# Where the first program part ends: after x and the QKV weights, or after all weight transfers

## The chip, the cores and the metric

The kernel runs on 1 core of one Trainium2 chip. The metric is the device time of one execution in microseconds (us); the time before is 1220.2 us, the median of 3 runs (1217.58 to 1220.44). Times inside the kernel come from one profiled execution of it; they are counted from the start of its span.

## The reference, cut to what matters

One decoder block over x, 2048 tokens of 256 numbers, with a context of 1601 tokens. All three stages add to x; the routed experts are the larger part of the last. What the change touches is the head of the first stage.

```
x = x + self_attention(layernorm(x); W_qkv, b_qkv, W_out, b_out)     # 1 head of 256, softmax over 2048
x = x + cross_attention(layernorm(x), ctx; Wq, Wk, Wv, Wo)           # 16 heads of 16, causal
x = x + ffn(layernorm(x); 1 shared expert, 8 routed, top 2, router_w)

qkv = x @ W_qkv + b_qkv;   q, k, v = split(qkv)
attn = softmax(q @ k.T / 16);   out = (attn @ v) @ W_out + b_out
```

## The kernel before, in words

The kernel is a sequence of program parts (`nc.Block()`). Inside a part each engine has its own stream and the streams meet only at semaphores. At the end of a part stands a barrier over all five engines: none begins the next part before every one has finished its own instructions of this one. For SyncE (SP), which issues the transfers, "finished" means that it has issued them, not that they have landed.

Part 1 (in `build`, from L1594) has two streams. SP issues 14 transfers: x in four pieces of 4 tiles (L1600), W_qkv (L1601), the bias of q and k (`b_qk`, L1602), the bias of v and the output bias, each repeated over the 128 partitions (`b_rows`, L1604 and L1606), W_out (L1608), the four cross-attention weights (L1610) and the router's weights (L1611). GpSimd fills two identity matrices and some constants. VectorE, ScalarE and TensorE have nothing in this part.

Part 2 is `qkv_phase`. x is taken in four chunks of 512 tokens (index c). For each chunk VectorE computes the layernorm statistics (`stats` L110, `mv` L113, `var_eps` L115), GpSimd the power -1/2 (L123), VectorE the normalised rows `xn` (L130), TensorE transposes them into `p_t` (L241), ScalarE casts `p_t` to its high bfloat16 part (L217) and VectorE forms the low part (L179). TensorE then makes 24 products for q and k (`p_qk`, L254) and 24 for v (`p_v`, L263), and ScalarE and VectorE write each result as a high and a low part (L225 and L230, L168 and L174). The weights are split in the same way, once: ScalarE casts `w_qkv` (L220), and VectorE forms the rest (L192).

The order is written out by hand. VectorE does statistics 0, statistics 1, rows 0, the low part of the weights, the low part of chunk 0, statistics 2, rows 1, statistics 3, rows 2, rows 3, and only then, after a wait for all of `s_w`, the low parts of the results. GpSimd does the four powers and then adds the output bias to x, chunk by chunk (L208). ScalarE's first instruction of its own waits for `s_w` at 64, which is W_qkv and the three bias transfers together:

```
a.wait_ge(m.s_w, 16 * m.EARLY)          # EARLY = 4: w_qkv, b_qk, two of b_rows
a.copy(whl[:, 0], m.w_qkv[:]).then_inc(s_wh, 1)
```

VectorE's statistics of chunk c wait for x's piece c (`s_x[c]`). SP issues the four pieces of the context in this part (L157, L159) and then waits for `s_later`, the six weights that later parts use.

Of the kernel before, what the change touches and what calls it, by code (L numbers as in the profile page):

```python
# [15 lines left out]
P = 128  # L16
D = 256
# [113 lines left out]
                        m.mv[:, t, 0:1], m.rstd[:, t:t + 1], ALU.subtract, ALU.mult).then_inc(s_xn, 1)  # L131


def qkv_phase(nc, m, qk, vv):

    with ExitStack() as st:
# [12 lines left out]
        with nc.Block() as block:  # L151
            @block.sync
            def _(sp):

                assert (NC - 1) * TPC == NTC - 1
                for c in range(NC - 1):
                    sp.dma_start(m.ctx_sb[:, c].rearrange("p (t d) -> p t d", d=D),  # L157
                                 m.ctx_in[0, c * CH:(c + 1) * CH].rearrange("(t p) d -> p t d", p=P)).then_inc(m.s_cx[c], 16)
                sp.dma_start(m.ctx_sb[0:CTX_LAST, NC - 1, 0:D], m.ctx_in[0, S_CTX - CTX_LAST:S_CTX, :]  # L159
                             ).then_inc(m.s_cx[NC - 1], 16)  # L160
                sp.wait_ge(m.s_later, 16 * m.LATER)
# [1365 lines left out]
def build(nc, x, ctx_in, W_qkv, b_qkv, W_out, b_out, WqT, WkT, WvT, WoT,  # L1527
          shared_up, shared_down, routed_up, routed_down, router_w, out):
    with ExitStack() as top:
        def sb(name, shape, dt=F32, st=top):  # L1530
            return st.enter_context(nc.sbuf_tensor(name, shape, dt))

        def pb(name, shape, dt=F32, st=top):
            return st.enter_context(nc.psum_tensor(name, shape, dt))

        def sem(name, st=top):
            return st.enter_context(nc.semaphore(name))

        def dram(name, shape, dt):
            return nc.dram_tensor(name, shape, dt, kind="Internal").ap()  # L1540

        w_img = dram("w_img", [E + 1, P, WCOLS], BF16)
        q2_parts = dram("q2_parts", [3, HEADS, DK, T], BF16)
        k2_parts = dram("k2_parts", [3, HEADS, DK, T], BF16)
        neg_rows = dram("neg_rows", [NG * NC, 2, GH * TPC, P], BF16)
        x_slots = dram("x_slots", [SLOTS, 2 * D], BF16)
        y_slots = dram("y_slots", [ROUTED * RB, D], F32)

        x_res = sb("x_res", [P, NT * D])
        ident = sb("ident", [P, P])  # L1550
        identb = sb("identb", [P, P], BF16)
        w_rt = sb("w_rt", [P, KC, E])
        stats = sb("stats", [P, NT, 6])
        mv = sb("mv", [P, NT, 2])
        var_eps = sb("var_eps", [P, NT])
        neg_half = sb("neg_half", [P, NT])
        rstd = sb("rstd", [P, NT])

        xhl = sb("xhl", [P, NT, 2, D], BF16)
        w_shared = sb("w_shared", [P, WCOLS], BF16)  # L1560
        s_ws = sem("shared_weights_in")

        ctx_sb = xhl[:].rearrange("p t r d -> p (t r d)").bitcast(F32).rearrange("p (c n) -> p c n", c=NC)
        s_cx = [sem(f"ctx_in{c}") for c in range(NC)]
        logits_bank = top.enter_context(ExitStack())

        att = top.enter_context(ExitStack())
        w_x = sb("w_x", [P, 4, KC, D], F32, att)

        sa = top.enter_context(ExitStack())  # L1570
        w_qkv = sb("w_qkv", [P, KC, 3 * D], F32, sa)
        w_out = sb("w_out", [P, KC, D], F32, sa)
        b_rows = sb("b_rows", [P, 2 * D], F32, sa)
        b_qk = sb("b_qk", [P, 2 * KC], F32, sa)

        m = Shared()
        m.sb, m.pb, m.sem, m.x_res, m.ident = sb, pb, sem, x_res, ident
        m.identb, m.b_rows, m.b_qk, m.w_qkv = identb, b_rows, b_qk, w_qkv
        m.w_out, m.w_x, m.w_rt, m.stats, m.mv = w_out, w_x, w_rt, stats, mv
        m.var_eps, m.neg_half, m.rstd, m.w_img, m.q2_parts = var_eps, neg_half, rstd, w_img, q2_parts  # L1580
        m.k2_parts, m.neg_rows, m.x_slots, m.y_slots, m.ctx_in = k2_parts, neg_rows, x_slots, y_slots, ctx_in
        m.ctx_sb, m.s_cx = ctx_sb, s_cx
        m.xhl, m.w_shared, m.s_ws, m.logits_bank = xhl, w_shared, s_ws, logits_bank
        m.shared_up, m.shared_down, m.routed_up, m.routed_down, m.out = shared_up, shared_down, routed_up, routed_down, out

        m.s_x = [sem(f"x_in{c}") for c in range(NC)]
        m.s_w, m.s_later = sem("qkv_weights_in"), sem("later_inputs_in")
        m.EARLY, m.LATER = 4, 6  # L1590
        with ExitStack() as st:
            s_fill = sem("filled", st)
            s_sel = sem("selected", st)
            with nc.Block() as block:  # L1594
                @block.sync
                def _(sp):
                    xv = x.rearrange("a (t p) d -> p (a t) d", p=P)
                    xr = x_res[:].rearrange("p (t d) -> p t d", d=D)
                    for c in range(NC):
                        sp.dma_start(xr[:, TPC * c:TPC * (c + 1), :], xv[:, TPC * c:TPC * (c + 1), :]).then_inc(m.s_x[c], 16)  # L1600
                    sp.dma_start(w_qkv[:], W_qkv.rearrange("(k p) n -> p k n", p=P)).then_inc(m.s_w, 16)  # L1601
                    sp.dma_start(b_qk[:], b_qkv[0:2 * D].rearrange("(m p) -> p m", p=P),  # L1602
                                 allow_slow_non_contiguous=True).then_inc(m.s_w, 16)
                    sp.dma_start(b_rows[:, 0:D], b_qkv[2 * D:3 * D].rearrange("(a n) -> a n", a=1).to_broadcast([P, D])  # L1604
                                 ).then_inc(m.s_w, 16)
                    sp.dma_start(b_rows[:, D:2 * D], b_out.rearrange("(a n) -> a n", a=1).to_broadcast([P, D])  # L1606
                                 ).then_inc(m.s_w, 16)
                    sp.dma_start(w_out[:], W_out.rearrange("(k p) n -> p k n", p=P)).then_inc(m.s_later, 16)  # L1608
                    for n, w in enumerate((WqT, WkT, WvT, WoT)):
                        sp.dma_start(w_x[:, n], w.rearrange("(k p) n -> p k n", p=P)).then_inc(m.s_later, 16)  # L1610
                    sp.dma_start(w_rt[:], router_w.rearrange("(k p) n -> p k n", p=P)).then_inc(m.s_later, 16)  # L1611

                @block.gpsimd
                def _(g):
                    g.memset(ident[:], 0.0).then_inc(s_fill, 1)
                    g.memset(identb[:], 0.0).then_inc(s_fill, 1)
                    g.memset(neg_half[:], -0.5)
                    g.memset(ctx_sb[:, NC - 1], 0.0)
                    g.wait_ge(s_fill, 2)
                    for eye in (ident, identb):  # L1620
                        g.affine_select(out=eye[:], in_=eye[:], compare_op=ALU.not_equal, fill=1.0, base=0,
                                        pattern=[[-1, P]], channel_multiplier=1).then_inc(s_sel, 1)

        qk = [sb(f"qk{r}", [P, 2 * KC, T], BF16, sa) for r in range(2)]
        vv = [sb(f"vv{r}", [P, NT * D], BF16, sa) for r in range(2)]
        qkv_phase(nc, m, qk, vv)
        self_attention_phase(nc, m, qk, vv)
        sa.close()
        with ExitStack() as xa:
            ctx2 = sb("ctx2", [P, NT, HEADS * DK], F32, xa)  # L1630
            v2 = sb("v2", [P, NTC, HEADS, DK + 1], F32, xa)

            m.qs = sb("qs", [STACK + 2, 2, GH * T], BF16, xa)
            m.ks = sb("ks", [STACK + 2, 2, GH * KT], BF16, xa)
            m.mask = sb("mask", [P, P], BF16, xa)
            m.parts = sb("parts", [P, 2, 3, KC, CH], BF16, xa)
            m.s_parts = [sem(f"parts_stored{r}", xa) for r in range(2)]
            m.s_stack = [sem(f"stacks_in{r}", xa) for r in range(2)]
            m.s_tail = sem("first_group_tail_in", xa)
            cross_projection_phase(nc, m, v2)  # L1640
            cross_attention_phase(nc, m, v2, ctx2)

            m.p_lg = pb("p_lg", [P, 2 * NT + 1, E], F32, logits_bank)
            output_and_router_phase(nc, m, ctx2)
        att.close()
        experts_phase(nc, m)
# [23 lines left out]
```

## Time and profile before

| | us |
|---|---|
| median of 3 runs | 1220.2 (1217.58 to 1220.44) |
| the profiled execution | 1218.35 |
| its span | 1216.5 |
| around the span | 1.85 |
| PE busy | 1110.0 (91%) |
| DVE busy | 763.1 (63%) |
| ACT busy | 478.2 (39%) |
| POOL busy | 306.3 (25%) |

The profile names the engines PE (TensorE), PEld (its weight loads), DVE (VectorE), ACT (ScalarE), POOL (GpSimd) and SP (SyncE). A "q" behind the name (SPq, PEq) is the engine's sequencer, which issues transfers, waits and branches. L254 is line 254 of the kernel before. The granted clock of TensorE is a share of its full 2.4 GHz; 0.50 is 1.2 GHz. The share of busy time is an average over the whole span; the change lies in its first 20 us.

### The profile page before, as it was taken

How to read it: one execution, taken by the hardware profiler on the slowest of the kernel's cores; microseconds unless marked ns; L12 is line 12 of the kernel's file. 1: busy time of each engine (PE TensorE's matmuls, PEld its weight loads, DVE VectorE, ACT ScalarE, POOL GpSimd, SP SyncE). 2: the span in 40 equal slices, each digit the busy share in tenths (PEclk: the TensorE clock that was granted, in tenths of full speed). 3: DMA queues.
4: the chain of work that ended last, by engine and by line, in shares of the span. 5: the costliest groups of instructions: out<-in, count | busy, mean ns of one | idle time of the engine just before them, and what ended most of it. 6: DMA issues, size and time to landing. Idle time of an engine off the chain costs nothing. (4 is left out here: it accounts for less than half of the span.)

```text
span 1216.5 us, 22468 instructions
## 1 busy us (share of the span) xinstructions
PE 1110.0 (91%) x8285; PEld 698.6 (57%) x8286; DVE 763.1 (63%) x1506; ACT 478.2 (39%) x664; POOL 306.3 (25%) x192
## 2 busy tenths in 40 slices
PE   3789999998859999999999999988999999999992
PEld 1456777676522333334333333267988888888881
DVE  5645544555849988888888887047645444444454
ACT  2333443343321566666666666833112211221120
POOL 2208999920400100100010010023630000000046
PEclk9899999999976999999999999987999999999996
DMA  6056777710283500610250000013951111111124
GB/s 201 1 198 208 240 243 244 239 69 2 100 177 52 68 2 2 75 21 2 35 62 2 1 2 1 1 69 148 425 183 51 44 51 43 52 44 51 36 83 143
DMA packets 59516, 111.70 MB, mean 92 GB/s; under 512 B 6013, under 2 KB 47934, under 8 KB 55998
## 3 DMA queue, kind: packets, MB, share of 16 engines
q1 hardware_dynamic: 56382, 102.46, 29.4%
q0 software_dynamic: 3072, 8.39, 2.1%
q8 instruction: 42, 0.69, 0.2%
q14 instruction: 20, 0.16, 0.0%
HBM read 66.40 MB, written 44.43 MB: 91 GB/s over the span
## 5 line engine op out<-in xcount | busy, mean ns | idle before, releaser
L868 DVE TENSOR_REDUCE mx_part<-p_ring 128x1 f32<-128x512 f32 (+4 forms) x640 | 333.8, 578 | 49.7 <-PE p_ring L784 31.8
L839 ACT ACTIVATE pw<-p_st 128x1024 f32<-128x1024 f32 (+4 forms) x296 | 258.0, 919 | 165.6 <-PE p_st L755 164.8
L784 PE MATMUL p_ring<-ks,qs 96*128 96x512 bf16 (+4 forms) x640 | 201.1, 355 | 22.5 <-DMA qs<-q_parts 13.8
L784 PEld LDWEIGHTS p_ring<-ks,qs 96*128 96x128 bf16 x640 | 58.9, 98 | 190.6 <-DVE mx_part L868 138.7
L755 PE MATMUL p_st<-qs,ks 98*128 98x512 bf16 (+4 forms) x592 | 158.5, 355 | 1.6 <-ACT pw L839 0.9
L772 PE MATMUL p_acc<-pw,vg 128*32 128x512 f32 (+4 forms) x1184 | 142.4, 553 | 2.5 <-POOL pw L854 2.0
L1433 ACT ACTIVATE h<-p_h 128x1024 f32<-128x1024 f32 x52 | 53.2, 1023 | 230.8 <-PE p_h L1047 230.8
L854 POOL TENSOR_SCALAR_AFFINE_SELECT pw<-pw 128x512 f32<-128x512 f32 (+1 forms) x52 | 33.0, 634 | 402.4 <-ACT pw L839 402.4
L1047 PE MATMUL p_h<-xT,w_sb 128*128 128x256 bf16 x1104 | 124.6, 273 | 1.4 <-DVE xT L1445 0.4
L1060 PE MATMUL p_y<-w_sb,xhl 128*128 x1104 | 124.3, 273 | 0.0
L1047 PEld LDWEIGHTS p_h<-xT,w_sb 128*128 x1104 | 106.8, 98 | 16.9 <-issue 4.0
L1060 PEld LDWEIGHTS p_y<-w_sb,xhl 128*128 128x128 bf16 x1104 | 106.9, 98 | 12.2
L1358 POOL DMA_INDIRECT w_sb<-y_slots,slot_idx x32 | 32.4, 1013 | 281.5 <-DMA y_slots<-ysb 272.1
L333 PE MATMUL p_o<-vv,ppT 128*128 128x256 bf16 x768 | 94.5, 273 | 2.8 <-DVE ppT L398 2.6
L1453 DVE CAST xhl<-h 128x1024 bf16<-128x1024 f32 x52 | 36.2, 696 | 91.0 <-ACT h L1433 91.0
L312 PE MATMUL p_s<-qk 128*128 128x512 bf16 x384 | 88.0, 379 | 4.6 <-ACTq L440 2.7
L496 POOL TENSOR_TENSOR whl<-w,zeros 128x2048 bf16<-128x2048 f32 x18 | 81.4, 4520 | 23.9 <-DMA w<-in_L_ffn_routed_up 23.9
L333 PEld LDWEIGHTS p_o<-vv,ppT 128*128 128x128 bf16 x768 | 73.6, 98 | 15.4 <-DVE ppT L398 7.5
L755 PEld LDWEIGHTS p_st<-qs,ks 98*128 98x128 bf16 (+1 forms) x592 | 52.5, 99 | 51.3 <-ACT pw L839 17.8
L452 ACT CAST ppT<-p_pt 128x512 bf16<-128x512 f32 x64 | 37.5, 585 | 107.8 <-PE p_pt L322 105.7
L498 POOL TENSOR_TENSOR whl<-w,whl 128x2048 bf16<-128x2048 f32 x18 | 73.3, 4072 | 1.4
L398 DVE TENSOR_TENSOR ppT<-p_pt,ppT 128x512 bf16<-128x512 f32 x64 | 44.3, 692 | 41.6 <-ACT ppT L452 41.3
(158 smaller groups left out, 1291.7 us busy)
## 6 DMA issues: line engine op xcount, KB each, us to landing
w_img<-whl SPq DMA_DIRECT2D x18, 1024.0 KB, 4.9
w_sb<-w_img SPq DMA_DIRECT2D x8, 2048.0 KB, 25.1
w<-in_L_ffn_routed_up SPq DMA_DIRECT2D x8, 1024.0 KB, 6.9
w<-in_L_ffn_routed_down SPq DMA_DIRECT2D x8, 1024.0 KB, 7.5
xb<-x_slots SPq DMA_DIRECT2D x26, 256.0 KB, 2.7
x_slots<-zeros SPq DMA_DIRECT2D x23, 256.0 KB, 3.3
y_slots<-ysb SPq DMA_DIRECT2D x23, 256.0 KB, 2.2
ks<-k_parts SPq DMA_DIRECT2D x24, 208.0 KB, 7.8
```

The source lines that it names most:

```text
L312: last = pe.matmul(p_s[:, c, :], qk[a][:, k, ds(i * P, P)], qk[b][:, KC + k, c * CH:(c + 1) * CH], start=(n == 0), stop=(n == 3 * KC - 1))
L333: last = pe.matmul(p_o[:], ppT[:, g, a, b * P:(b + 1) * P], vv[w][:, kt * D:(kt + 1) * D], start=(kt == 0 and n == 0), stop=(kt == NT - 1 ...
L496: g.tensor_tensor(whl[:, r, 0, :], w32[:, r, :], zeros[:], ALU.add).then_inc(s_wh, 1)
L498: g.tensor_tensor(whl[:, r, 1, :], w32[:, r, :], whl[:, r, 0, :], ALU.subtract).then_inc(s_wlo, 1)
L755: last = pe.matmul(p_st[0:keys[j], pair, h, off:CH], ks[:, g % 2, hh * KT + j * P:hh * KT + j * P + keys[j]], qs[:, g % 2, hh * T + c * CH ...
L772: last = pe.matmul(p_acc[32 * hh:32 * hh + 32, off:CH], vg[0:keys[j], g % 2, j, hh, :], pw[0:keys[j], n % PRING, hh, off:CH], start=(j == ...
L784: last = pe.matmul(bank[:, 0:w], qs[0:STACK, g % 2, h * T + i * P:h * T + (i + 1) * P], ks[0:STACK, g % 2, h * KT + k0:h * KT + k0 + w], s ...
L839: a.activation(pw[0:keys[j], n % PRING, 2 * pair:2 * pair + 2, off:CH], p_st[0:keys[j], pair, :, off:CH], ACT.Exp, scale=1.0 / 4.0).then_i ...
L868: v.reduce_max(mx_part[:, h * TPC + i % TPC, k0 // CH:k0 // CH + 1], bank[:, 0:w], AX_X).then_inc(s_taken, 1)
L1047: last = pe.matmul(p_h[:, f * rows:(f + 1) * rows], w[:, ds(w0 + UP + (wp * KC + k) * F + f * P, P)], xT[:, (xp * KC + k) * rows:(xp * KC ...
L1060: last = pe.matmul(p_y[:, a, 0:D], hT[:, hp, f * rows + a * P:f * rows + (a + 1) * P], w[:, ds(w0 + DOWN + (wp * NF + f) * D, D)], start=( ...
L1433: a.activation(h32[:, half], p_h[:, half], ACT.Gelu).then_inc(s_ge, 1)
```

## The change

The transfers stay the same and in the same order on SP. The nine from `b_qk` to `w_rt` move from the end of part 1 to the head of SP's stream in part 2, ahead of the context's pieces. `qkv_phase` gets the tensors as an argument more.

```diff
+                b_qkv, b_out, W_out, w_cross, router_w = weights
+                sp.dma_start(m.b_qk[:], b_qkv[0:2 * D].rearrange("(m p) -> p m", p=P),
+                             allow_slow_non_contiguous=True).then_inc(m.s_w, 16)
+                for n, row in enumerate((b_qkv[2 * D:3 * D], b_out)):
+                    sp.dma_start(m.b_rows[:, n * D:(n + 1) * D], row.rearrange("(a n) -> a n", a=1).to_broadcast([P, D])
+                                 ).then_inc(m.s_w, 16)
+                sp.dma_start(m.w_out[:], W_out.rearrange("(k p) n -> p k n", p=P)).then_inc(m.s_later, 16)
+                for n, w in enumerate(w_cross):
+                    sp.dma_start(m.w_x[:, n], w.rearrange("(k p) n -> p k n", p=P)).then_inc(m.s_later, 16)
+                sp.dma_start(m.w_rt[:], router_w.rearrange("(k p) n -> p k n", p=P)).then_inc(m.s_later, 16)
 
                 assert (NC - 1) * TPC == NTC - 1
                 for c in range(NC - 1):
@@
                     sp.dma_start(w_qkv[:], W_qkv.rearrange("(k p) n -> p k n", p=P)).then_inc(m.s_w, 16)
-                    sp.dma_start(b_qk[:], b_qkv[0:2 * D].rearrange("(m p) -> p m", p=P),
-                                 allow_slow_non_contiguous=True).then_inc(m.s_w, 16)
-                    sp.dma_start(b_rows[:, 0:D], b_qkv[2 * D:3 * D].rearrange("(a n) -> a n", a=1).to_broadcast([P, D])
-                                 ).then_inc(m.s_w, 16)
-                    sp.dma_start(b_rows[:, D:2 * D], b_out.rearrange("(a n) -> a n", a=1).to_broadcast([P, D])
-                                 ).then_inc(m.s_w, 16)
-                    sp.dma_start(w_out[:], W_out.rearrange("(k p) n -> p k n", p=P)).then_inc(m.s_later, 16)
-                    for n, w in enumerate((WqT, WkT, WvT, WoT)):
-                        sp.dma_start(w_x[:, n], w.rearrange("(k p) n -> p k n", p=P)).then_inc(m.s_later, 16)
-                    sp.dma_start(w_rt[:], router_w.rearrange("(k p) n -> p k n", p=P)).then_inc(m.s_later, 16)
```

SP's stream at the program's start, before; the two branches at L1594 and L152 are the end of part 1 and the entry of part 2, with the barrier between them:

```order
2 L1601 DMA w_qkv<-in_L_attn_W_qkv 128x2x768
3 L1602 DMA b_qk<-in_L_attn_b_qkv 128x4x1
4 L1604 DMA b_rows<-in_L_attn_b_qkv 128x256
5 L1606 DMA b_rows<-in_L_attn_b_out 128x256
6 L1608 DMA w_out<-in_L_attn_W_out 128x2x256
7 L1610 DMA w_x<-in_L_xattn_Wq 128x2x256
8 L1610 DMA w_x<-in_L_xattn_Wk 128x2x256
9 L1610 DMA w_x<-in_L_xattn_Wv 128x2x256
10 L1610 DMA w_x<-in_L_xattn_Wo 128x2x256
11 L1611 DMA w_rt<-in_L_ffn_router_w 128x2x8
12 L1594 UNCONDITIONAL_BRANCH
13 L152 UNCONDITIONAL_BRANCH
```

The same stretch of SP now:

```order
2 L1612 DMA w_qkv<-in_L_attn_W_qkv 128x2x768
3 L1605 UNCONDITIONAL_BRANCH
4 L152 UNCONDITIONAL_BRANCH
5 L156 DMA b_qk<-in_L_attn_b_qkv 128x4x1
6 L159 DMA b_rows<-in_L_attn_b_qkv 128x256
7 L159 DMA b_rows<-in_L_attn_b_out 128x256
8 L161 DMA w_out<-in_L_attn_W_out 128x2x256
9 L163 DMA w_x<-in_L_xattn_Wq 128x2x256
10 L163 DMA w_x<-in_L_xattn_Wk 128x2x256
11 L163 DMA w_x<-in_L_xattn_Wv 128x2x256
12 L163 DMA w_x<-in_L_xattn_Wo 128x2x256
13 L164 DMA w_rt<-in_L_ffn_router_w 128x2x8
```

The two branches with the barrier have moved ahead of the nine transfers; among themselves the transfers stand as they stood. On the other engines the instructions and their order are the same.

## Rows read from the trace of the kernel before

**Rows 1.** Who waited for whom, 0 to 40 us: total, times, longest, in us.

```profile
DVE stats L110 <- PEq L1594: 12.7, 1, 12.7
ACT L220 <- PEq L1594: 12.6, 1, 12.6
PE p_qk L254 <- DVE xnT L179: 9.5, 2, 7.1
```

**Rows 2.** Order of time, 0 to 13 us: start, duration in us, engine, line, operation.

```profile
0.80 2.09 SPq L1600 DMA_DIRECT2D x_res<-in_x  x4
...
2.93 0.68 SPq L1601 DMA_DIRECT2D w_qkv<-in_L_attn_W_qkv  x1
3.66 0.59 SPq L1602 DMA_DIRECT2D b_qk<-in_L_attn_b_qkv  x1
4.29 1.40 SPq L1604 DMA_DIRECT2D b_rows<-in_L_attn_b_qkv  x1
5.74 0.43 SPq L1606 DMA_DIRECT2D b_rows<-in_L_attn_b_out  x1
...
11.76 0.47 SPq L1611 DMA_DIRECT2D w_rt<-in_L_ffn_router_w  x1
12.63 2.34 SPq L157 DMA_DIRECT2D xhl<-in_ctx  x3
12.63 1.28 ACT L220 ACT_TABLE_LOAD   x1 [12.63 <-PEq L1594]
12.67 1.41 DVE L110 BATCH_NORM_STATS2 stats<-x_res 128x6 f32<-128x256 f32 x4 [12.67 <-PEq L1594]
```

**Rows 3.** Transfers, 0 to 29 us: the queue; issues with KB each, us to landing.

```profile
q1 hardware_dynamic: 6494, 6.11, 68.8%
...
w_qkv<-in_L_attn_W_qkv SPq DMA_DIRECT2D x1, 768.0 KB, 8.5
...
b_rows<-in_L_attn_b_out SPq DMA_DIRECT2D x1, 128.0 KB, 7.8
```

**Rows 4.** Tile x_res: us from issue to landing of its four transfers.

```profile
DMA to landing us min/median/max: 4.0/5.5/6.9
```

**Rows 5.** Order of time, 13.9 to 24 us.

```profile
13.92 1.47 ACT L220 CAST w_qkv_hl<-w_qkv 128x1536 bf16<-128x1536 f32 x1
...
16.26 1.38 DVE L130 TENSOR_SCALAR xn<-x_res,mv,rstd 128x256 f32<-128x256 f32 x4
...
17.55 1.75 DVE L192 TENSOR_TENSOR w_qkv_hl<-w_qkv,w_qkv_hl 128x1536 bf16<-128x1536 f32 x1
...
17.69 1.97 PE L241 MATMUL p_t<-ident,xn 128*128 128x128 f32 x8 [17.69 <-DVE xn L130]
19.69 1.01 ACT L217 CAST xnT<-p_t 128x1024 bf16<-128x1024 f32 x1 [4.30 <-PE p_t L241]
20.74 1.23 DVE L179 TENSOR_TENSOR xnT<-p_t,xnT 128x1024 bf16<-128x1024 f32 x1 [1.44 <-ACT xnT L217]
21.88 1.39 DVE L110 BATCH_NORM_STATS2 stats<-x_res 128x6 f32<-128x256 f32 x4
...
22.11 3.19 PE L254 MATMUL p_qk<-xnT,w_qkv_hl 128*128 128x512 bf16 x8 [2.45 <-DVE xnT L179]
```

**Rows 6.** Order of time, 26 to 57 us.

```profile
26.75 8.76 DVE L130 TENSOR_SCALAR xn<-x_res,mv,rstd 128x256 f32<-128x256 f32 x8
...
27.99 7.04 POOL L208 TENSOR_TENSOR x_res<-x_res,b_rows 128x1024 f32<-128x1024 f32 x3
...
35.43 2.71 DVE L168 SCALAR_TENSOR_TENSOR qk<-p_qk,b_qk,qk 128x512 bf16<-128x512 f32 x4
...
39.34 8.26 PE L254 MATMUL p_qk<-xnT,w_qkv_hl 128*128 128x512 bf16 x24 [7.09 <-DVE xnT L179]
...
50.93 5.34 PE L254 MATMUL p_qk<-xnT,w_qkv_hl 128*128 128x512 bf16 x24
```

**Rows 7.** Busy time by engine in a stretch; the number behind POOL is the granted clock.

```profile
35.00:39.00 4.00, 0.00 (x0) 0.00 (x0) 4.00 (x7) 0.00 (x0) 2.38 (x2) 0.50 0.00 0
```

More of the change, by code:

```diff
@@ L131, in layernorm_rows, with qkv_phase @@
                         m.mv[:, t, 0:1], m.rstd[:, t:t + 1], ALU.subtract, ALU.mult).then_inc(s_xn, 1)
-def qkv_phase(nc, m, qk, vv):
+def qkv_phase(nc, m, qk, vv, weights):
     with ExitStack() as st:
@@ L1625, in build @@
         vv = [sb(f"vv{r}", [P, NT * D], BF16, sa) for r in range(2)]
-        qkv_phase(nc, m, qk, vv)
+        qkv_phase(nc, m, qk, vv, (b_qkv, b_out, W_out, (WqT, WkT, WvT, WoT), router_w))
         self_attention_phase(nc, m, qk, vv)
```

## Prediction

> **What bounds the kernel now.** I read three views, and only for the first 60 us, since nothing behind part 2 is touched.
>
> First, who waited for whom. VectorE and ScalarE each stand for 12.6 to 12.7 us until PE's sequencer leaves part 1: nobody computes before that [rows 1]. The order of time shows what keeps the barrier shut. SP issues transfers from 0.80 until 11.76 + 0.47 = 12.23, and 0.40 later, at 12.63, part 2 begins on SP and ScalarE, at 12.67 on VectorE [rows 2]. SP is done with W_qkv at 2.93 + 0.68 = 3.61; the 8.6 us after that belong to the nine transfers that move.
>
> Second, where the data is meanwhile. x's four pieces land 4.0 to 6.9 us after their issue [rows 4]. The first is there at 0.80 + 4.0 = 4.8. The last was issued a little before 2.89, at about 2.4, and lands at about 9.3. Equal pieces on one queue, so 1.5 apart: 4.8, 6.3, 7.8, 9.3. W_qkv lands at 2.93 + 8.5 = 11.4, and the output bias, the last of the four transfers in `s_w`, at 5.74 + 7.8 = 13.5 [rows 2, 3]. So the layernorm could start some 8 us earlier than it does; the weights' cast could not, because ScalarE waits there for all four of `s_w`. In the kernel before this wait is hidden: the activation table loads from 12.63 to 13.91, and the cast starts at 13.92 [rows 2, 5].
>
> Third, the chain from the barrier to the first product: statistics, rows of chunk 0 at 16.26, transposes 17.69 to 19.66, ScalarE's copy 19.69 to 20.70, VectorE's low part 20.74 to 21.97, the first product at 22.11, while VectorE goes on with statistics 2 at 21.88 [rows 5]. From there VectorE sets the pace. It is busy without a break past 35.43, where the first low part of a result begins, eight rows taking 8.76 us beside GpSimd's bias additions; TensorE waits 7.09 us for it and starts chunk 1 at 39.34 [rows 6]. What moves VectorE's statistics 2 moves the rest of the program.
>
> **The change part by part.**
>
> The transfers. Their order on SP is unchanged. b_qk is now issued at 3.61 + 0.40 = 4.01 in place of 3.66, so everything moved is issued 0.35 later. I expect this not to be seen in the landings. The output bias is issued 5.74 + 0.35 = 6.1, and at that time x is still landing (to 9.3) and W_qkv comes behind it (11.4): it has to queue for over 5 us in any case. Bounds for its landing: late, 13.5 + 0.35 = 13.9; early, with W_qkv itself at 11.4. I take 13.5, because queue, bytes ahead and order are the same. The three others of `s_w` are ahead of it. The six of `s_later` and the context's pieces are wanted only at the end of part 2, tens of microseconds later; a shift of 0.35 costs nothing there.
>
> The barrier. Part 2 begins at 4.0 in place of 12.6. GpSimd's fills are the only other work of part 1 and are no bound: its first power waits for VectorE anyway. Now the chain, by the durations of the rows:
>
> - VectorE starts statistics 0 when x's first piece is there, 4.9. From its start to rows 0 it took 16.26 - 12.67 = 3.59, so rows 0 run at 8.5 to 9.9 (the second piece, 6.3, is there before statistics 1 at 6.7). The transposes began 17.69 - 12.67 = 5.02 after it: 9.9 to 11.9. All this now lies under the wait for the weights.
> - ScalarE loads its table at 4.0, under the same wait, and stands until 13.54. With 0.05 to wake (PE to ScalarE takes 0.03 in [rows 5], ScalarE to VectorE 0.04): cast 13.59 to 15.06. Its copy of `p_t` follows, 15.1 to 16.1.
> - VectorE forms the weights' low part after the cast: 15.10 to 16.85. Before, it stood beside the transposes, at 17.55, where TensorE's way was the longer one. Here it is exposed: 1.75 us that were hidden are now on the path.
> - Chunk 0's low part follows at 16.85 in place of 20.74, statistics 2 at 17.99 in place of 21.88, the first product at 22.11 - 20.74 + 16.85 = 18.2.
>
> The gain is 20.74 - 16.85 = 3.9 us. So of the 8.6 us by which the barrier comes earlier, 4.7 go to the wait for the last bias and to the weights' low part behind it. With the bounds of the landing the gain is 3.5 (at 13.9) to 6.0 (at 11.4; the transposes, done at 11.9, and the copy still fit under the cast and the low part).
>
> What stands behind statistics 2 keeps its order and its partners. GpSimd's bias additions come after the fourth power, so they meet the same rows on VectorE as before and cost the same; I count nothing for them. TensorE has slack in chunk 0. It is the one that waits at 39.34.
>
> TensorE's clock. In 35 to 39 the granted clock is 0.50 after TensorE had stood since 39.34 - 7.09 = 32.25 [rows 7], and the 24 products of chunk 1 take 8.26 us, where the same 24 of chunk 2, at 50.93, take 5.34 [rows 6]. The change lets TensorE stand just as long in the same place, but the moments at which the clock falls and rises need not keep their place in the program. Bounds: all 24 at the full clock, 2.9 less; all at the lower one, 3 x 3.19 = 9.6 by the eight products at 22.11 [rows 5], 1.3 more. I take no change.
>
> The sum: 1218.35 - 3.9 = 1214.5 against the profiled execution's own time. That execution lies 1.85 under the median of the three runs, and the four times spread over 2.9 us. From the median it would be 1220.2 - 3.9 = 1216.3. The result will be a median too, so I stay near the second and say 1216.0.
>
> **The rivals.**
>
> *The new part's code is not there* (the one that ends slower). Part 2 is entered at 4.0, while the transfer engines are full of x. If an engine had to fetch instructions there, and the fetch queued like data, it would take what a transfer issued in that minute takes, about 8 us. SP would go on at 12.0, issue b_qk, b_rows and the output bias in 0.59 + 1.40 + 0.43 [rows 2], and with at least the 4.0 us of x's first piece [rows 4] the bias would land at 18.5. The first product would be at 18.5 + 4.7 = 23.2, 1.1 later than before: 1218.35 + 1.1 = 1219.5, or 1221.3 from the median. It decides as soon as SP's entry is held up by 7 us. Against it: in the first 29 us the transfers' view lists one queue only, the data's, so that no instruction packet went by even around the barrier at 12.2 [rows 3]; the engines passed it in 0.40. The Trainium skill speaks against the change here: Runtime: NRT & Kernel Launch, section Instruction fetch mechanics, says that a taken branch to a page outside the window the sequencer holds forces a fetch by DMA before execution goes on. No row shows how far the window reaches. By that rule with a miss the time would be this rival's, without one the forecast's.
>
> *The gain is there and the clock eats it.* By 39.34 TensorE is 3.9 earlier, but the low clock lasts longer in chunk 1 (+1.3, its bound) and once more by as much at a later stand of TensorE. 1220.2 - 3.9 + 2.6 = 1218.9. For it: the four known times differ by 2.9 with nothing changed. Against it: it is as likely to fall the other way.
>
> *More than forecast.* The biases land nearer to W_qkv, or chunk 1 finds the full clock: 1220.2 - 6.0 = 1214.2 by the one, 1216.3 - 2.9 = 1213.4 by the other. For it: the profile before had a nearly whole low stretch in chunk 1. Against the first: the order on the queue is untouched.
>
> **How the numbers follow.** Forecast 66%, code not there 6%, clock eats it 16%, more 12%. The likeliest gives 1216.0; its own range, with landing bounds and the spread of runs, is 1214.0 to 1218.0. For 8 in 10 I reach over parts of the rivals on both sides: 1213.0 to 1219.0. A measurement of this kernel tells about 0.3% from no change, 3.7 us, so faster means under 1216.5. The forecast sits close to that line: of its 66 I give 48 to faster, with the 12 of "more" that is 0.60. The code rival's own times, up to 1221.3, are slower than before but under the 1223.9 from which slower would be told; a longer stall than the 8 us would be over it. I give that and a stray run 0.04. Same takes the remaining 0.36.
>
> **What would show it.** In the profile of the changed kernel: SP's b_qk issued at about 4.0; VectorE's statistics 0 at 4.9 and not at 4.0; transposes over by 12; the table load near 4; the cast at 13.6 (this is the step that the rest hangs on); the weights' low part right behind it at 15.1; the first product at 18.2; the start of chunk 1 at 35.4, and the following stage 3.9 earlier than its place before. Wrong it would be if the output bias lands at another time than 13.5, if an instruction queue shows up in the first 10 us, or if VectorE is held at another place between 18 and 35.

## The result, and the profile after

The changed kernel takes 1214.15 us in the median of nine runs (1212.05 to 1217.78), the kernel before 1218.82 in nine runs beside them (1216.93 to 1221.76). The ratio is 0.9962, with a 95% interval of 0.9947 to 0.9978: 4.6 us less, by the interval 2.7 to 6.5. The profiled execution took 1214.42 us with a span of 1212.6, 3.9 less than the 1216.5 before. The forecast was 1216.0.

Who waited for whom in the first 40 us of the changed kernel (total, times, longest, in us), the answer to [rows 1]:

```profile
ACT w_qkv_hl L231 <- DMA b_rows<-in_L_attn_b_out: 7.9, 1, 7.9
...
DVE w_qkv_hl L203 <- ACT w_qkv_hl L231: 4.9, 1, 4.9
DVE stats L110 <- DMA x_res<-in_x: 4.8, 1, 4.8
ACT L231 <- PEq L1605: 4.0, 1, 4.0
```

The one wait for the end of part 1 has become two kinds of wait for data. VectorE waits 4.8 us, from the start of the span, for x's first piece, and ScalarE, after 4.0 us of barrier and its table load, waits 7.9 us for the output bias, the last transfer in `s_w`; VectorE then stands 4.9 us for ScalarE's cast. The order of time of the changed kernel (start, duration, engine, line, operation), against [rows 2, 5, 6]:

```profile
2.93 0.66 SPq L1612 DMA_DIRECT2D w_qkv<-in_L_attn_W_qkv  x1
3.99 0.37 SPq L156 DMA_DIRECT2D b_qk<-in_L_attn_b_qkv  x1
3.99 1.28 ACT L231 ACT_TABLE_LOAD   x1 [3.99 <-PEq L1605]
...
4.83 1.41 DVE L110 BATCH_NORM_STATS2 stats<-x_res 128x6 f32<-128x256 f32 x4 [4.83 <-DMA x_res<-in_x]
5.72 0.42 SPq L159 DMA_DIRECT2D b_rows<-in_L_attn_b_out  x1
...
8.41 1.38 DVE L130 TENSOR_SCALAR xn<-x_res,mv,rstd 128x256 f32<-128x256 f32 x4
...
9.85 1.97 PE L252 MATMUL p_t<-ident,xn 128*128 128x128 f32 x8 [9.85 <-DVE xn L130]
...
13.21 1.47 ACT L231 CAST w_qkv_hl<-w_qkv 128x1536 bf16<-128x1536 f32 x1 [7.94 <-DMA b_rows<-in_L_attn_b_out]
...
14.72 1.76 DVE L203 TENSOR_TENSOR w_qkv_hl<-w_qkv,w_qkv_hl 128x1536 bf16<-128x1536 f32 x1 [4.93 <-ACT w_qkv_hl L231]
16.39 1.22 DVE L190 TENSOR_TENSOR xnT<-p_t,xnT 128x1024 bf16<-128x1024 f32 x1
17.53 1.40 DVE L110 BATCH_NORM_STATS2 stats<-x_res 128x6 f32<-128x256 f32 x4
...
17.76 7.33 PE L265 MATMUL p_qk<-xnT,w_qkv_hl 128*128 128x512 bf16 x24 [5.94 <-DVE xnT L190]
...
22.40 8.78 DVE L130 TENSOR_SCALAR xn<-x_res,mv,rstd 128x256 f32<-128x256 f32 x8
...
23.64 7.06 POOL L219 TENSOR_TENSOR x_res<-x_res,b_rows 128x1024 f32<-128x1024 f32 x3
...
31.10 2.71 DVE L179 SCALAR_TENSOR_TENSOR qk<-p_qk,b_qk,qk 128x512 bf16<-128x512 f32 x4
...
34.99 0.13 PEld L265 LDWEIGHTS p_qk<-xnT,w_qkv_hl 128*128 128x128 bf16 x2 [6.70 <-DVE xnT L190]
35.40 6.86 PE L265 MATMUL p_qk<-xnT,w_qkv_hl 128*128 128x512 bf16 x23 [6.82 <-DVE xnT L190]
```

b_qk goes out at 3.99, the layernorm of chunk 0 and its transposes are over at 9.85 + 1.97 = 11.8, and then no computing engine does anything until the cast at 13.21. Behind it stands the chain of the prediction: the weights' low part at 14.72, chunk 0's low part at 16.39, the first product at 17.76 where it was at 22.11. VectorE's eight rows beside GpSimd's additions take 8.78 us as before, and its first low part of a result starts at 31.10 where it was at 35.43. TensorE's row at 35.40 lacks one of the 24 products of chunk 1; their weights are loaded from 34.99 on, and that is where chunk 1 starts, 4.35 us before its old 39.34. So the opening is worth 4.35 us in this pair of executions.

### The profile page after: what moved, and what is told of

Read it like the earlier page. It is cut to its first block and busy times, and to the rows that moved or that the text cites. A ratio compares the mean times of both kernels' runs of the same rounds, so it can differ in the third digit from the quotient of the medians.

```text
span 1212.6 us, 22450 instructions
## 1 busy us (share of the span) xinstructions
PE 1111.1 (92%) x8267; PEld 699.0 (58%) x8286; DVE 763.4 (63%) x1506; ACT 478.1 (39%) x664; POOL 307.5 (25%) x192
## 5 line engine op out<-in xcount | busy, mean ns | idle before, releaser
L795 PE MATMUL p_ring<-ks,qs 96*128 96x512 bf16 (+4 forms) x640 | 201.0, 355 | 21.8 <-DMA qs<-q_parts 13.2
L1058 PEld LDWEIGHTS p_h<-xT,w_sb 128*128 x1104 | 107.0, 98 | 16.7 <-issue 4.0
```

The lines of the kernel that those rows point to most:

```text
L795: last = pe.matmul(bank[:, 0:w], qs[0:STACK, g % 2, h * T + i * P:h * T + (i + 1) * P], ks[0:STACK, g % 2, h * KT + k0:h * KT + k0 + w], s ...
L1058: last = pe.matmul(p_h[:, f * rows:(f + 1) * rows], w[:, ds(w0 + UP + (wp * KC + k) * F + f * P, P)], xT[:, (xp * KC + k) * rows:(xp * KC ...
```

## Experiments

Nine kernels were run. The first group asks what the changed opening waits for, the second what else stands in it. The "first product" is the first of TensorE's for q and k, the "first low part" VectorE's first of a result of chunk 0. These three columns are us from the start of the span in one profiled execution each. Each ratio is to executions of the kernel before that were taken beside that kernel; their medians were 1218.9 for e1 to e4, 1218.4 for e5 to e8 and 1220.5 for e9.

| kernel | cast of W_qkv starts | first product | first low part | median us | ratio to before, 95% interval |
|---|---|---|---|---|---|
| before | 13.92 | 22.11 | 35.43 | 1218.82 | 1 |
| changed | 13.21 | 17.76 | 31.10 | 1214.15 | 0.9962, 0.9947 to 0.9978 |
| e1, wait split | 11.51 | 16.06 | 29.39 | 1214.59 | 0.9951, 0.9931 to 0.9972 |
| e2, before, wait split | 13.45 | 21.63 | 34.96 | 1218.74 | 0.9994, 0.9980 to 1.0009 |
| e3, biases in part 1 | 12.69 | 17.23 | 30.57 | 1214.81 | 0.9967, 0.9953 to 0.9981 |
| e4, last bias later | 17.19 | 21.73 | 35.05 | 1219.15 | 0.9995, 0.9981 to 1.0008 |
| e5, W_qkv third | 8.31 | 14.34 | 27.68 | 1212.14 | 0.9948, 0.9929 to 0.9968 |
| e6, additions late | 12.73 | 17.27 | 24.66 | 1207.93 | 0.9906, 0.9882 to 0.9930 |
| e7, before, additions late | 12.96 | 21.15 | 28.53 | 1210.47 | 0.9928, 0.9907 to 0.9948 |
| e8, changed with e5 and e6 | 8.26 | 14.26 | 21.64 | 1203.56 | 0.9886, 0.9866 to 0.9906 |
| e9, TensorE kept busy | 13.29 | 17.84 | 31.15 | 1215.55 | 0.9967, 0.9948 to 0.9985 |

**e1: ScalarE's cast waits for W_qkv alone.** In the changed kernel.

```diff
-                a.wait_ge(m.s_w, 16 * m.EARLY)            # 4: w_qkv and three bias transfers
+                a.wait_ge(m.s_wq, 16)                     # w_qkv alone, a semaphore of its own
                 a.copy(whl[:, 0], m.w_qkv[:]).then_inc(s_wh, 1)
                 copy_xnT(0)
+                a.wait_ge(m.s_w, 16 * m.EARLY)            # 3: the biases
```

> Edit on the changed kernel: W_qkv gets a semaphore of its own, ScalarE's cast waits for it alone, and the wait for the three biases stands behind the first copy of the transposed rows. Theory A (in the changed kernel the last bias holds the cast: it starts at 13.21 us, though W_qkv is there at 2.93 + 8.5 = 11.4): the cast starts at 11.5, the weights' low part at 13.0, the first product at 16.0 in place of 17.76; the whole is 1.7 us shorter, about 1212.5. Theory B (the clock and the spread of runs made the gain, the bias is beside the point): the first product stays within 0.3 of 17.76 and the time at about 1214.

The order of time and the waits of e1:

```profile
11.51 1.47 ACT L231 CAST w_qkv_hl<-w_qkv 128x1536 bf16<-128x1536 f32 x1 [6.22 <-DMA w_qkv<-in_L_attn_W_qkv]
...
13.02 1.76 DVE L203 TENSOR_TENSOR w_qkv_hl<-w_qkv,w_qkv_hl 128x1536 bf16<-128x1536 f32 x1 [3.22 <-ACT w_qkv_hl L231]
...
16.06 7.48 PE L266 MATMUL p_qk<-xnT,w_qkv_hl 128*128 128x512 bf16 x24 [4.23 <-DVE xnT L190]
```

The cast's own row names the transfer that released it, W_qkv, at 11.51, and the first product follows at 16.06, 1.7 earlier. The opening behaves as theory A says. The time does not show it: 1214.59, and its interval covers the changed kernel's ratio. In the profiled executions TensorE begins the scores of the next stage at 63.33 in e1 and 64.88 in the changed kernel, 1.55 apart, and the cross attention's at 355.6 and 356.0, 0.4 apart. The opening's 1.7 us are there at 63 and mostly gone at 356; where they go is read at the end of the next section. This profiled execution was also the slowest of the five of e1, which run from 1209.14 to 1215.25.

**e2: the same split in the kernel before.**

> The same split of the wait on the kernel before. Theory A (there the barrier at 12.6 and the table load to 13.91 hold the cast, not the bias at 13.5, and the cast is not on the path at all): cast at 13.92, first product at 22.1, time as before within 0.1%. Theory B (the wait for the biases costs by itself): the first product comes 1 to 2 us earlier.

No change: ratio 0.9994. The cast starts right behind the table load, which begins at the barrier. The barrier itself fell at 12.15 in this execution, 0.5 earlier than in that of [rows 2], because SP's issue of the last cross-attention weight took 2.20 us in place of 2.68; all stages up to the first product are earlier by just that. So the split gains nothing as long as the barrier holds.

**e3: the three biases back in part 1, only the six later weights moved.** The barrier falls at 6.6.

> Edit on the changed kernel: the three bias transfers go back into the first part, only the six later weights stay at the head of the second. The barrier then falls at about 6.6 us in place of 4.0. Theory A (the last bias sets the cast at 13.2 whatever the barrier does, while the layernorm of chunk 0 has some us to spare): rows of chunk 0 at 10.2 to 11.6, transposes until 13.6, first product within 0.3 of 17.76, time as the changed kernel's. Theory B (each us of the barrier counts): first product at about 20.3, time 2.5 us longer, about 1216.7.

The order of time of e3:

```profile
6.62 1.28 ACT L226 ACT_TABLE_LOAD   x1 [6.62 <-PEq L1600]
6.67 1.41 DVE L110 BATCH_NORM_STATS2 stats<-x_res 128x6 f32<-128x256 f32 x4 [6.67 <-PEq L1600]
...
11.69 1.97 PE L247 MATMUL p_t<-ident,xn 128*128 128x128 f32 x8 [11.69 <-DVE xn L130]
12.69 1.47 ACT L226 CAST w_qkv_hl<-w_qkv 128x1536 bf16<-128x1536 f32 x1 [4.78 <-DMA b_rows<-in_L_attn_b_out]
...
17.23 8.26 PE L260 MATMUL p_qk<-xnT,w_qkv_hl 128*128 128x512 bf16 x24 [3.58 <-DVE xnT L185]
```

The barrier comes 2.6 us later than in the changed kernel, everything up to the transposes 1.8 us later (11.69 against 9.85), and the first product is not late at all: 17.23, since the bias landed 0.5 earlier in this execution (the forecast was within 0.3 of 17.76). Ratio 0.9967. The six transfers behind the biases are what had to leave part 1; whether the biases leave it too does not matter.

**e4: the output bias behind the other weights.**

> Edit on the changed kernel: the output bias is issued behind the router's weights, the last of the weights, so it lands with them at about 17.5 us; the barrier stays at 4.0. Theory A: the cast waits for it, starts at about 17.6, the first product comes at about 22.1 as in the kernel before, and the whole gain is gone: 1218.5. Theory B (the earlier barrier is the gain): first product at 17.8, time as the changed kernel's, about 1214.

The order of time of e4:

```profile
4.02 1.28 ACT L233 ACT_TABLE_LOAD   x1 [4.02 <-PEq L1607]
...
9.86 1.97 PE L254 MATMUL p_t<-ident,xn 128*128 128x128 f32 x8 [9.86 <-DVE xn L130]
11.37 0.53 SPq L159 DMA_DIRECT2D b_rows<-in_L_attn_b_out  x1
...
17.19 1.47 ACT L233 CAST w_qkv_hl<-w_qkv 128x1536 bf16<-128x1536 f32 x1 [11.88 <-DMA b_rows<-in_L_attn_b_out]
...
21.73 6.84 PE L267 MATMUL p_qk<-xnT,w_qkv_hl 128*128 128x512 bf16 x24 [9.90 <-DVE xnT L192]
```

The barrier is at 4.0 and the transposes at 9.86, as in the changed kernel, and the whole gain is gone: first product 21.73, ratio 0.9995. One late transfer of 128 KB on the semaphore of the first weights costs as much as the closed barrier did. e3 and e4 together leave no room for the rival in which each microsecond of barrier counts.

**e5: W_qkv issued third, with the split of e1.**

```diff
                     for c in range(NC):
+                        if c == 2:
+                            sp.dma_start(w_qkv[:], W_qkv.rearrange("(k p) n -> p k n", p=P)).then_inc(m.s_wq, 16)
                         sp.dma_start(xr[:, TPC * c:TPC * (c + 1), :], xv[:, TPC * c:TPC * (c + 1), :]).then_inc(m.s_x[c], 16)
-                    sp.dma_start(w_qkv[:], W_qkv.rearrange("(k p) n -> p k n", p=P)).then_inc(m.s_wq, 16)
```

> Edit on the kernel of e1: W_qkv is issued third, behind two pieces of x and ahead of the other two. Theory A (after e1 the landing of W_qkv at 11.4 holds the cast, and the landing follows the bytes ahead on the queue): W_qkv lands at about 8.6, the cast runs from 8.7, and now the transposes until 11.8 are the longer way; the first product comes at about 14.3, 3.5 us before the changed kernel's 17.76; time about 1210.7. Theory B (the landing depends on the queue as a whole): cast within 1 us of e1's 11.5 and first product near 16.

The cast starts at 8.31 and the first product at 14.34, 3.4 before the changed kernel's: the landing follows the bytes ahead of it. Now the cast is over before the transposes, and ScalarE's copy waits 2.14 us for these. The time is 1212.14; that is better than before, and its interval does not part it from the changed kernel.

**e6: GpSimd's additions of the output bias wait for all rows of the layernorm.** The prediction took it that VectorE's eight rows at 8.76 us would stay as they are. This asks why they take that long.

```diff
                 g.wait_ge(m.s_w, 16 * m.EARLY)
+                g.wait_ge(s_xn, NC * TPC)
                 for c in range(NC):
```

> Edit on the changed kernel, one wait more: GpSimd's four additions of the output bias wait until VectorE has written all rows of the layernorm. Theory A (the additions hold VectorE's rows back: 8 rows take 8.78 us beside them, 4 rows alone 1.38): the 8 rows take about 2.8 us, chunk 1 starts on TensorE at about 29.4 in place of 34.99, TensorE stands so briefly that its clock does not fall, and the time is 5.6 to 7.5 us shorter, about 1207.5. Theory B (something else in VectorE's stream is slow there, or the additions are as much in the way of the low parts behind): 8 rows still take over 6 us, or the low parts grow by what the rows lose; time within 1.5 us of 1214.

The order of time of e6:

```profile
17.27 6.99 PE L266 MATMUL p_qk<-xnT,w_qkv_hl 128*128 128x512 bf16 x24 [5.46 <-DVE xnT L190]
...
21.91 2.83 DVE L130 TENSOR_SCALAR xn<-x_res,mv,rstd 128x256 f32<-128x256 f32 x8
...
24.66 2.72 DVE L179 SCALAR_TENSOR_TENSOR qk<-p_qk,b_qk,qk 128x512 bf16<-128x512 f32 x4
...
24.88 9.27 POOL L220 TENSOR_TENSOR x_res<-x_res,b_rows 128x1024 f32<-128x1024 f32 x4 [1.55 <-issue]
...
28.79 5.13 PE L266 MATMUL p_qk<-xnT,w_qkv_hl 128*128 128x512 bf16 x23 [1.04 <-DVE xnT L190]
```

The eight rows take 2.83 us in place of 8.78. The duration of one (ns, min/median/max) tells how, for the eight in the changed kernel and then for all that e6 has at this line:

```profile
L130 DVE TENSOR_SCALAR xn<-x_res,mv,rstd x8: 399/408/2436, 22.4 to 30.8; 128x256 f32<-128x256 f32 x8
```

```profile
L130 DVE TENSOR_SCALAR xn<-x_res,mv,rstd x32: 401/407/413, 8.4 to 317.8; 128x256 f32<-128x256 f32 x32
L130 DVE TENSOR_SCALAR rows<-x_res,mv,rstd x16: 402/408/2521, 803.6 to 818.3; 128x256 f32<-128x256 f32 x16
```

Beside the additions most rows still take 0.41 us, and the longest 2.44: about as long as one of GpSimd's additions (7.06 us for three). Of the 32 rows `xn` in e6 none is over 0.41. The 16 `rows` of a later stage do reach 2.52, and there one addition of GpSimd still stands beside eight of them:

```profile
813.79 4.94 DVE L130 TENSOR_SCALAR rows<-x_res,mv,rstd 128x256 f32<-128x256 f32 x8
...
815.25 2.36 POOL L1022 TENSOR_TENSOR x_res<-x_res,rows 128x1024 f32<-128x1024 f32 x1
```

Eight rows take 2.83 us beside no addition, 4.94 beside one of 2.36 and 8.78 beside three. So a row isn't slowed a little, it waits an addition out; three such rows make the 6 us. The Trainium skill (SBUF — State Buffer, section SBUF: two separate sides) describes a pair of ports that GpSimd shares with VectorE, when the latter works in a two-port mode or reads two inputs from SBUF: whichever instruction starts first has the pair to its end, and "the other fully blocks". These durations agree with it; that the ports are the reason no run here shows.

The additions take as long as before (9.27 us for four, where three took 7.06 and the fourth 2.34), now all beside low parts that read PSUM, and the first four of those are not slowed: 2.72 against 2.71, which had one addition beside them. TensorE stands 1.04 us before chunk 1 in place of some 7, its clock does not fall there, and its products run at the full rate (5.13 for 23). Ratio 0.9906; the median is 6.2 us under the changed kernel's.

**e7: the same wait in the kernel before.**

> The same wait added to the kernel before. If the two costs are independent (the opening sets when VectorE's statistics 2 begin, the additions what follows), this gains as much here as in e6, 5.6 to 7.5 us on the kernel before, about 1212; the first product stays at about 21.6 to 22.1. If the additions only hurt because of the earlier opening, no gain: 1219.

Ratio 0.9928, the median 7.9 us under the 1218.37 of the runs beside it. The first product is at 21.15, earlier than forecast, because SP's issue of the last cross-attention weight took 1.74 us here and the barrier fell at 11.66. The stretch from the first product to the first low part is 7.38 us here and 7.39 in e6, where it was 13.3 in both kernels without the wait: the two costs are independent, and the second is the larger (5.9 against 4.35).

**e8: the changed kernel with the split, W_qkv third and the late additions.**

> The changed kernel with all of it: split wait, W_qkv third, additions after the rows. If the gains add: first product at 14.3, chunk 1 at about 26, time 1214.1 - 3.5 - 6.5 = 1204. If TensorE or ScalarE becomes the bound of the opening: first product at 14.3 all the same, and less than 8 us gained on the changed kernel.

1203.56 us, ratio 0.9886 with an interval of 0.9866 to 0.9906: faster than both kernels, and 0.4 us from the forecast. The span of its profiled execution is 14.7 less than before, where TensorE's first score product comes 16.7 earlier (53.53 against 70.22) and the cross attention's first 13.8 earlier (346.3 against 360.1).

**e9: TensorE kept busy ahead of the first product.** It repeats chunk 0's transposes three times into a bank that is still free.

```diff
                 transposes(0)
+                for _ in range(3):
+                    for k in range(KC):
+                        for j in range(TPC):
+                            pe.transpose(p_v[:, j, k * P:(k + 1) * P],
+                                         xn[:, 0, j * D + k * P:j * D + (k + 1) * P], m.ident[:])
                 pe.wait_ge(s_wl, 1)
```

> Edit on the changed kernel: behind the transposes of chunk 0 TensorE does them three times more into p_v, whose bank nobody has used yet, while it would stand waiting for the weights (11.8 to 17.76 us). Their results are overwritten. Theory A (VectorE sets the pace in chunk 0 and TensorE has slack): the clock has risen by the first product, the 24 products of chunk 0 take about 5.4 us in place of 7.33, and still chunk 1 starts at about the same distance, 17.2 us, behind the first product; time as the changed kernel's within its spread, about 1214. Theory B (TensorE's low clock in chunk 0 costs): chunk 1 starts 1 to 2 us closer to the first product, and the time is 1 to 2 us shorter.

TensorE's order of time in e9:

```profile
9.75 1.97 PE L252 MATMUL p_t<-ident,xn 128*128 128x128 f32 x8 [9.75 <-DVE xn L130]
11.51 4.42 PE L261 MATMUL p_v<-ident,xn 128*128 128x128 f32 x24
17.84 5.34 PE L270 MATMUL p_qk<-xnT,w_qkv_hl 128*128 128x512 bf16 x23 [1.91 <-DVE xnT L190]
...
35.05 7.16 PE L270 MATMUL p_qk<-xnT,w_qkv_hl 128*128 128x512 bf16 x23 [8.38 <-DVE xnT L190]
```

The products of chunk 0 take 5.34 us for 23 in place of 7.33 for 24, and nothing comes of it: from the weights' low part to the first low part of a result it is 31.15 - 14.80 = 16.35 us, in the changed kernel 31.10 - 14.72 = 16.38, and TensorE stands 8.38 us before chunk 1, longer than in the changed kernel. What it saves it waits. (The granted clock reads 1.00 for chunk 0 in both kernels; the difference shows in the pace alone.) Ratio 0.9967, as the changed kernel.

## Why the prediction was right, and where it was off

- **The barrier.** Forecast at 4.0, found at 3.99. It moved by 8.6 us; the first product moved by 4.35. The second number holds for this pair: with the same part 1 the first product came at 21.63 in e2 and at 21.15 in e7, where it was at 22.11 in the kernel before.
- **x first.** Statistics 0 at 4.83 (forecast 4.9), rows 0 at 8.41 (8.5), transposes 9.85 to 11.8 (9.9 to 11.9).
- **The landing of the last bias.** Forecast 13.54, found at 13.2: 5.72 + 7.5. The step is mis-sized by 0.3 us, and in the direction opposite to the bound that a later issue would have given. The issue itself was not 0.35 later, as was taken for everything that moved: b_qk went out at 3.99 in place of 3.66, but its issue took 0.37 us in place of 0.59 and that of the next bias 1.26 in place of 1.40, so the output bias went out at 5.72 where it had been at 5.74. The 0.05 to wake ScalarE is not seen either, so that the cast starts 0.38 earlier than forecast (13.21 against 13.59). It is no property of the change: with the same bytes ahead of it the bias released the cast at 12.7 in e3 and e6, at 13.2 in the changed kernel and at 13.3 in e9. A landing time read from one execution of a full queue is good to about half a microsecond here.
- **The exposed low part of the weights.** Forecast 1.75 on the path. It is there at 14.72, 1.76 long; the next instruction starts at 16.39, 0.09 before its end at 16.48, and that gave another 0.1. With the 0.38 of the cast's start the gain is 4.35 in place of 3.9.
- **The rest of VectorE's stream.** Forecast unchanged, and it is: from statistics 2 to the first low part 35.43 - 21.88 = 13.55 before, 31.10 - 17.53 = 13.57 now.
- **TensorE's clock.** Taken as no change. In the profiled executions it gave and took. The products of chunk 1 end at 35.40 + 6.86 = 42.26 where they ended at 47.60, so there 5.34 us are won in place of 4.35. The first scores give it back. TensorE's order of time at the head of the self attention, in the changed kernel:

```profile
64.88 7.04 PE L323 MATMUL p_s<-qk 128*128 128x512 bf16 x23 [2.66 <-ACTq L451]
```

and busy time by engine in three stretches, the number behind POOL being the granted clock:

```profile
64.00:66.00 2.00, 1.07 (x5) 0.53 (x7) 0.53 (x1) 0.00 (x0) 0.88 (x1) 1.00 0.00 0
66.00:70.00 4.00, 4.00 (x12) 1.44 (x11) 1.38 (x2) 0.00 (x0) 0.93 (x1) 0.57 0.53 179
70.00:72.00 2.00, 1.92 (x9) 0.68 (x7) 0.74 (x2) 0.00 (x0) 0.00 (x0) 1.00 1.00 339
```

The kernel before ran its first 24 score products in 5.35 us from 70.22 on; here 23 take 7.04, with a granted clock of 0.57 from 66 to 70. That lead of 5.34 is down to 75.57 - 71.92 = 3.65 at their end, and the span ends 3.9 earlier. At the cross attention's first product the lead is 4.1 (360.1 against 356.0). So the clock's bounds, 2.9 less and 1.3 more, were drawn for chunk 1 alone; the places where the clock fell in one execution and not in the other lay elsewhere too. That the span's 3.9 is the very number forecast is luck: 0.46 more in the opening, 1.0 more in chunk 1, 1.7 less at the scores and small changes behind them. The bound of 1.3 was too small besides. It took all eight products at 22.11 for slow ones, but from 24.62 on their weights follow faster (17 loads in 3.63 us). In the first part of chunk 1, in the kernel before, one product's weights follow the other's by 0.42 to 0.43 us:

```profile
39.74 0.15 PEld L254 LDWEIGHTS p_qk<-xnT,w_qkv_hl 128*128 128x128 bf16 x1 [0.27 <-issue]
40.16 0.15 PEld L254 LDWEIGHTS p_qk<-xnT,w_qkv_hl 128*128 128x128 bf16 x1 [0.28 <-issue]
```

Twenty-four of that would take about 10.2 us, 2.0 more than the 8.26.
- **The rivals.** *Code not there*: the barrier takes 0.4 us as before, and in the first 25 us the transfers' view of the changed kernel lists one queue only:

```profile
q1 hardware_dynamic: 6494, 6.11, 77.8%
```

By the Trainium skill's rule (Runtime: NRT & Kernel Launch, section Instruction fetch mechanics) the branch was then within what the sequencers held; the trace agrees, since no fetch and no stall stands at 4.0. (Over the first 29 us the view has one instruction packet, so that it went by after 25 us.) *The clock eats it*: it happened in part, 1.7 us at the first scores (5.34 down to 3.65), after 1.0 won in chunk 1, and the nine runs of the changed kernel span 5.7 us. *More than forecast*: by the landing 0.3, not 2.1, and by chunk 1's clock 1.0, not 2.9. That an earlier release would bring the 6.0 of its bound is what e1 shows: first product at 16.06, 6.05 before that of the kernel before.

The median came out 1.85 below the forecast of 1216.0. Most of it is where the sum was started (1216.3, of which 0.3 was then taken off): the median of the three runs shown, 1220.2, lay 1.4 above that of nine, 1218.8. From 1218.8 the 3.9 give 1214.9; of the 0.8 that are left, 0.46 are the cast's start and the overlap in the profiled execution, and the rest is inside the interval.

Where e1 loses its lead over the changed kernel can be read from the traces: at the first products of the cross attention's preparation (`p_m`), where the clock fell in e1 and not in the changed kernel. First the changed kernel, then e1, an order row and a stretch each (the number behind POOL is the granted clock):

```profile
291.60 1.98 PE L687 MATMUL p_m<-rT,w_x 128*128 128x512 f32 x4 [1.10 <-ACT rT L618]
288.00:292.00 4.00, 2.12 (x13) 1.38 (x12) 2.74 (x13) 1.01 (x1) 0.37 (x1) 1.00 0.00 0
```

```profile
290.05 3.68 PE L688 MATMUL p_m<-rT,w_x 128*128 128x512 f32 x4 [1.10 <-ACT rT L619]
288.00:292.00 4.00, 2.90 (x11) 1.63 (x11) 3.83 (x20) 1.01 (x1) 1.14 (x2) 0.76 0.00 0
```

e1 comes there 1.55 earlier, its four products take 1.7 longer, and the lead is gone. The same 3.68 for four products stands in e8 at 280.25, where the kernel before takes 1.98 at 295.26; another 1.7 e8 had lost at its second group of scores (18 in 5.74 us from 60.86, against 4.06 from 77.55). The granted clock was 0.57 from 280 to 284 and 0.74 from 60 to 64. These two losses make the 2.9, but for 0.4 that e8 wins back behind them.

What stays open: why the clock fell at these places in one execution and not in another, and what the medians would be with the clock the same; no run held it the same.

## What to carry to other kernels

A barrier at the end of a program part waits for the issue of every transfer in it; keep in the first part only what the first engines need, and then read which semaphore is late next. Here that was one that held the first weights together with three small biases, so the change was worth 4.35 us at the first product where the barrier moved by 8.6. Before working on an opening further, look for the instruction in the same chain whose time per item is out of line with its neighbours: 8.8 us for eight rows, where four took 1.4, cost more than the barrier did, and one wait on another engine brought them down to 2.8.

## What the runs showed of the hardware

- Two engines can slow each other without any semaphore between them. VectorE's scaling of 128x256 float32 rows, SBUF to SBUF, takes 2.83 us for eight alone and 8.78 beside GpSimd's 128x1024 float32 additions, because single ones last up to 2.44 in place of 0.41, while four low parts from PSUM take 2.71 and 2.72 with additions beside them (changed kernel and e6).
- The same stream of transfers issued in the same order by SP had one issue of 256 KB last 2.68 us in one execution, 2.20 in another and 1.74 in a third (the kernel before, e2, e7). With the same transfers ahead of it the output bias landed from 12.7 us after the start (e3, e6) to 13.5 (the kernel before).
- TensorE's clock can fall at a place in one execution and not in another of a kernel that differs only far ahead: four products of the same kind took 1.98 us at a granted clock of 1.00 and 3.68 where it was 0.76 (changed kernel and e1).
- The granted clock in the profile's rows does not tell TensorE's pace at the head of an execution. In the kernel before, six products of chunk 0 take 0.42 to 0.43 us each from 22.11 to 24.62 at a granted clock of 1.00; the same pace from 40 to 44 stands beside 0.50.
